# SyncE issues one load of FFN weights earlier in each of the first four steps of an attention and FFN kernel

## The diff under test

The call `fw_start(2 * s.g + 1)`, which waits for the transposes of the step's first unit and then issues the load of its second unit, is moved up within SyncE's program of a step. It now stands behind the placement of the second half of the current pair (`place(s.qkv(1), 1, 1)`), ahead of the load of v's weights, ahead of the placement `place(s.qkv(0), 0, 0)` and ahead of the load of `w_in`. It is in the program of the four steps of row 0 alone.

```diff
@@ -582,6 +582,8 @@
                     settle(sp)
                     table_load(0)
                 place(s.qkv(1), 1, 1)
+                if s.weights:
+                    fw_start(2 * s.g + 1)
                 sp.wait_ge(v_mm, 4 * s.n + 4)
                 settle(sp)
                 w_v_load((s.g + 1) % G)
@@ -593,8 +595,6 @@
                 sp.wait_ge(qk_mm, 4 * s.qkv(0) + 4)
                 settle(sp)
                 w_in_load(1, (s.g + 1) % G)
-                if s.weights:
-                    fw_start(2 * s.g + 1)
                 if s.ffn:
                     ffn_store(s.b - 1, 2 * s.g, 0, s.nf)
                     if not s.last:
```

## The computation

```python
x = x + attn(layernorm(x), W_in, b_in, W_out, b_out)   # q, k, v projections, RoPE, causal softmax, W_out
x = x + ffn(layernorm(x), w_gate, w_up, w_down)

def fp4_linear(x, w):
    xq = fp4_quant_dequant(x)
    wq = fp4_quant_dequant(w)
    return jnp.einsum('bsk,nk->bsn', xq, wq)

def ffn(x, w_gate, w_up, w_down):
    h = silu(fp4_linear(x, w_gate)) * fp4_linear(x, w_up)
    return fp4_linear(h, w_down)
```

## Baseline

| | |
|---|---|
| median of 3 runs | 3880.7 us |
| the profiled execution's own time | 3873.16 us |
| its span | 3871.4 us |
| PE busy | 3199.0 us (83%) |
| DVE busy | 2569.0 us (66%) |
| ACT busy | 1928.4 us (50%) |
| POOL busy | 1751.8 us (45%) |
| mean granted TensorE clock | 0.928 |
| transfers `h<-in_wg`, `h<-in_wu`, `h<-in_wd` | 3 + 3 + 2 |
| PE busy and granted clock, 217 to 242 us | 21.84 us, 1.00 |
| the same, 242 to 267 us | 4.45 us, 0.57 |
| the same, 267 to 277 us | 7.75 us, 0.71 |
| the same, 277 to 292 us | 12.64 us, 1.00 |

### Its profile

One profiled execution on the slowest core, in us unless ns is written; L12 is line 12 of the kernel. 1 busy time (PEld: TensorE's weight loads), 2 busy tenths in 40 slices (PEclk: granted clock), 3 DMA queues, 4 the chain that ended last, 5 costly groups with the idle time before them and its releaser, 6 DMA issues.

```text
span 3871.4 us, 76003 instructions
## 1 busy us (share of the span) xinstructions
PE 3199.0 (83%) x21879; PEld 2606.9 (67%) x21879; DVE 2569.0 (66%) x5148; ACT 1928.4 (50%) x4758; POOL 1751.8 (45%) x1952
## 2 busy tenths in 40 slices
PE   4666869888888988898888888889888988888865
PEld 3555657776777766776677767777667777777654
DVE  4444646667667676767766676676767677666767
ACT  3444535554554555555455545555555554555431
POOL 4333434444444454444444454444544444444431
PEclk8888989999999999999999999999999999999987
DMA  7232333323432333233333234323332333332320
GB/s 236 66 93 77 82 90 80 91 78 90 115 80 73 83 99 96 80 91 93 95 84 92 77 90 116 82 74 84 96 98 79 89 94 94 85 91 78 90 74 16
DMA packets 226651, 345.74 MB, mean 89 GB/s; under 512 B 56720, under 2 KB 101776, under 8 KB 226320
## 3 DMA queue, kind: packets, MB, share of 16 engines
q1 hardware_dynamic: 226320, 342.07, 32.4%
HBM read 112.21 MB, written 25.17 MB: 35 GB/s over the span
## 4 chain that ended last, share of the span: by engine, by line
PE 46%; DVE 26%; issue 12%; SPq 6%; POOL 4%; ACT 4%; DMA 2%; DVEq 1%; ACTq 0%; POOLq 0%
PE ps L756 9%; PE ps L773 8%; PE ps L651 7%; PE ps L653 7%; PE ps L652 7%; DVE nmax L1083 7%; DVE rot L1049 4%; PE ps L740 4%; PE ps L741 3%; POOL arena L1265 2%; DVE fstats L1004 2%; SPq L509 2%; SPq L508 2%; ACT arena L925 2%; DVE h L1014 2%
## 5 line engine op out<-in xcount | busy, mean ns | idle before, releaser
L1265 POOL TENSOR_SCALAR arena<-arena,rinv 128x128 f32<-128x128 f32 (+7 forms) x1029 | 778.5, 757 | 1851.1 <-DVE rinv L1091 1849.9
L902 ACT ACTIVATE arena<-ps,nmax 128x128 f32<-128x128 f32 (+7 forms) x1029 | 763.6, 742 | 1496.8 <-DVE nmax L1083 1490.8
L1083 DVE TENSOR_REDUCE nmax<-ps 128x1 f32<-128x128 f32 (+7 forms) x1029 | 769.2, 748 | 478.0 <-PE ps L743 471.1
L756 PE MATMUL ps<-identf,arena 128*128 128x128 f32 x4612 | 750.9, 289 | 332.2 <-POOL arena L1265 220.4
L756 PEld LDWEIGHTS ps<-identf,arena 128*128 128x128 f32 x4612 | 511.8, 145 | 434.5 <-issue 160.8
L925 ACT COPY arena<-ps 128x512 f32<-128x512 f32 (+3 forms) x1539 | 691.8, 484 | 122.0 <-PE ps L773 92.1
L740 PE MATMUL ps<-kh,qs 128*128 128x384 f32 (+5 forms) x1541 | 572.7, 373 | 109.7 <-ACT v L878 72.7
L773 PE MATMUL ps<-arena,v 128*64 128x256 f32 (+1 forms) x5120 | 556.7, 364 | 0.0
L741 PE MATMUL ps<-kl,qs 128*128 128x384 f32 (+5 forms) x1541 | 542.6, 353 | 0.0
L773 PEld LDWEIGHTS ps<-arena,v 128*64 128x64 f32 x5120 | 346.2, 137 | 165.9 <-issue 1.1
L1251 POOL TENSOR_TENSOR rot<-rot 128x512 f32<-128x512 f32 x263 | 357.6, 1360 | 91.0 <-DVE rot L1049 91.0
(11 more groups left out here) (222 smaller groups left out, 6220.1 us busy)
## 6 DMA issues: line engine op xcount, KB each, us to landing
qs<-rot SPq DMA_DIRECT2D x1040, 64.0 KB, 2.0
kh<-rot SPq DMA_DIRECT2D x1040, 64.0 KB, 2.0
kl<-rot SPq DMA_DIRECT2D x1040, 64.0 KB, 2.0
w_in<-win_split SPq DMA_DIRECT2D x65, 512.0 KB, 3.7
w_v<-wv_split SPq DMA_DIRECT2D x33, 512.0 KB, 3.3
w_out<-wout_split SPq DMA_DIRECT2D x33, 512.0 KB, 4.1
resid<-in_x SPq DMA_DIRECT2D x9, 1024.0 KB, 5.5
mid<-resid SPq DMA_DIRECT2D x32, 256.0 KB, 2.3
```

Source lines behind the costliest of these rows:

```text
L756: mm = pe.transpose(ps[:, 4 + tg % 2, j * P:(j + 1) * P], prob(u, (j0 + j) * P, P), identf[:, :])
L902: act.activation(prob(u, 0, w).rearrange("p (c k) -> p c k", k=chunk), src, ACT.Exp, bias=nmax[:, u % STATS:u % STATS + 1], scale=1.0, acc ...
L1083: dve.tensor_reduce(nmax[:, u % STATS:u % STATS + 1], ps[:, b0:b0 + w // chunk, 0:chunk], axis=AX.XY, op=ALU.max, negate=True).then_inc(ma ...
L1265: pool.tensor_scalar(pr, pr, rinv[:, u % STATS:u % STATS + 1], 1.0, ALU.mult, ALU.mult).then_inc(prob_ok, 1)
```

## On the chip

The edit saved 2.5% of the run time.

| | before | after |
|---|---|---|
| median | 3880.1 us (4 runs) | 3784.44 us (4 runs) |
| lowest to highest | 3878.11 to 3883.18 us | 3782.49 to 3787.57 us |
| the profiled execution's own time | 3873.16 us | 3785.51 us |
| its span | 3871.4 us | 3783.7 us |
| mean granted TensorE clock | 0.928 | 0.94 |

The ratio is 0.9754, with a 95% interval of 0.9737 to 0.977: the change takes 2.5% off, 95.7 us by the medians. Both kernels have 76003 instructions, and TensorE, VectorE, ScalarE and GpSimd have the same ones in the same order; only SyncE's order differs.

A forecast was written before the change was run, and what follows sets the result against it. It took VectorE's waits for the second unit's load, 98.3 us in seven waits, to stop all engines on the path that sets the end. Idle time, clock and small waits gave 3880.7 - 86 - 4 + 1 = 3792 us, range 3780 to 3804.

The forecast's parts named there:

- the whole wait goes: First four steps, second unit's quantisation: the load lands before VectorE asks, removing the longest waits, about 24 us each.
- less than the wait is gained: First four steps: GpSimd's next normalisation must follow its RoPE, so its idle time counts, 4 x 21.6 = 86 us.
- TensorE's clock gives back 4 us: TensorE in the stop and 10 us behind: up to 2 us a step return; 1 counted (an estimate), 4 in all.
- up to 1 us of small waits for the placement appears: Second half's placement ends near 278 us, next RoPE wants its buffer near 281 us; 1 us lost in all.
- the moved wait for the transposes might hold SyncE: Ahead of next pair's placement: RoPE and scores lose 5 us a step beyond the gain; 3900 us; chance of slower 0.01.

## Afterwards

### Why the prediction was right, and where its terms were off

The main cause. In each of the first four steps VectorE waited 23.9 to 24.4 us, 96.5 us in all, for the second unit of FFN weights, whose load SyncE issued only after 24 placement transfers and the load of `w_in`, at 0.63 us for each. In the second step VectorE had asked for it 4.5 us before the placement began, the issues took 15.8 us, and the load landed 4.0 us later. Issued ahead of them, in a gap in which SyncE had been idle, the load was there when it was wanted; the waits fell below 1 us and the median by 95.7 us, from 3880.1 to 3784.44 us. That it is the number of issues was shown twice: with 12 of the 24 transfers ahead of the load, and `w_in` behind it, the kernel took 3846.56 us and the waits were 14.7 to 16.7 us. With all 24 ahead but each carrying a quarter of the bytes it took 3878.01 us, with the waits at 24 us.

Point by point:

- **That the whole wait goes.** This held. The load was issued at 210.20 us in the second step, landed 3.9 us later, and was asked for at 219.44 us. The placement behind it started when RoPE released it, as before.
- **That less than the wait is gained, namely GpSimd's own idle time of 21.6 us a step, 86 us in four, since its next normalisation must follow its RoPE.** This held, in mechanism and size. The idle times were 21.25, 21.61, 21.22 and 21.86 us, 85.9 us in all. After the change GpSimd goes from RoPE to that normalisation without idling, and it starts 10.8 us later in all behind the start of the quantisation, so that 85.7 of the 96.5 us are gained up to there. VectorE's own instructions lengthen by 7.3 us in all while GpSimd works beside them, but this did not set the size: with the load issued behind v's weights instead, the four that lengthen (L1005, L1007, L1008 and L1010) took 13.8 us in four steps in place of 17.7 us, and the stretch from the start of the quantisation to the next sum into `resid` stayed within 0.02 us in three of the steps. With three of GpSimd's operations in each of these steps cut to an eighth, 4.75 of the 6.9 us by which this stretch had grown came back.
- **That TensorE's clock gives back 4 us.** This was near. From that normalisation to the sum into `resid` the time fell by 3.9 us in all, 3.4 us of it in TensorE's last transposes and the projection behind them, by 0.7, 0.6, 0.5 and 1.6 us in the four steps. In the fourth step the projection's matmuls started 0.21 us apart at a granted clock of 0.50 before and 0.12 us apart at 1.00 after, and the sum that waits for them came 1.2 us sooner after the first of them. The 1 us a step was chosen out of "up to 2" without a working, so part of the agreement is luck. And the clock did not come back everywhere: in the first 4.5 us of the stretch it was still 0.62 in the second step, which cost nothing, since GpSimd held the stretch there.
- **That up to 1 us of small waits for the placement appears.** None did: RoPE's waits for it are 11.6 us before and 11.8 us after. But the margin is thin. In the second step the last transfer of the second half was issued at 255.78 us and takes 2.0 us to land, and RoPE overwrote its source at 258.26 us.
- **That the moved wait for the transposes might hold SyncE.** It did not, since SyncE came to it with the transposes done.

From the first quantisation to the start of row 1's FFN the time fell by 90.7 us, from 495.66 to 404.98 us. Up to the four sums into `resid` 89.6 us of this are accounted for; the other 1.1 us lie in other slots and were not taken apart. The predicted saving is 89 us. The predicted 3792 us is 7.6 us above the measured 3784.44 us, and most of that difference is in no line of the traces: the profiled pair differs by 87.7 us, the medians by 95.7 us. The profiled execution of the kernel before (3873.16 us) was the quickest of all of its executions; the others took 3876.85 to 3888.43 us. From the start of row 1's FFN on, the profiled executions of all six kernels need 3297.6 to 3301.7 us, the kernel before 3298.6 and the changed one 3301.5 us, so behind row 0 the traces show no gain from the change. Why the other executions of the kernel before are 4 to 15 us longer than its profiled one stays open.

### What to carry to other kernels

Where an engine waits long for a small load, compare the load's own time from issue to landing (here 4 us) with the wait (24 us); if they differ, look at what the issuing queue did just before, and count instructions there, not bytes. A load whose buffer has long been free belongs ahead of a burst of transfers that waits for something later, in a gap of the queue; here it was free there. Expect somewhat less than the wait: work that the other engines did during the stop is no longer hidden, and here it cost 6.9 of 96.5 us. The idle time of the engine that went on longest during the stop is the better measure. GpSimd's was 85.9 us in four steps, and 85.7 us were gained up to its next instruction. That an engine's instructions grow longer does not show that they set the time: compare with a run in which they are shorter.

### What the hardware showed that was not expected

- The time to issue a transfer between SBUF tiles did not depend on its size: 64 KB and 16 KB transfers were both issued every 0.63 us, with the load behind them landing in 4.0 and 3.6 us. The Trainium skill, page "Perfetto Trace Analysis", section "What 'DMA-bound' means", lists the sequencer that issues transfers as a limit of its own beside the DMA engines. The trace agrees: in the 15.2 us in which the 24 placement transfers were issued, SyncE's queue had one in it but for gaps of 0.05 us, while the DMA engines were busy for a mean share of 0.39, and of 0.10 with a quarter of the bytes.
- VectorE's small operation on 128x32 elements took 0.18 us while GpSimd was idle and 0.82 us beside GpSimd's RoPE. A 128x512 product of two SBUF tiles took 0.69 us where it started ahead of GpSimd's operation and 1.80 us where it started just behind one. In these rows the instruction that started second was the one that took longer, and the busy time of VectorE rose by 10.9 us without one instruction more.
